# One shared-expert group's gate and up products placed ahead of the routed experts, its down product behind them

## The chip, the cores and the metric

The kernel runs on one core of one Trainium2 chip. The metric is the time on the device in microseconds (us). Engines are named as in the profile: PE (TensorE, with PEld for its weight loads), DVE (VectorE), ACT (ScalarE), POOL (GpSimd), SP (SyncE, which issues most DMAs).

## The reference

A gated cross-attention layer followed by a mixture-of-experts layer, all in float32, for 16 sequences of 256 tokens with 128 features and 1601 context rows each:

```python
x = x + tanh(g_xattn[0]) * xattn(ctx, ctx, layernorm(x), Wk, Wv, bv, Wq, bq, Wo, bo)
x = x + tanh(g_ffn[0]) * ffn(layernorm(x), router_w, expert_gate, ..., shared_down)

def ffn(x):                       # x: 4096 tokens x 128
    logits = x @ router_w.T       # 8 experts, the best one is taken
    xs = x * sigmoid(max(logits))
    h = silu(xs @ gate[e]) * (xs @ up[e])          # 256 hidden features
    moe_out = h @ down[e]
    sh = silu(x @ shared_gate) * (x @ shared_up) @ shared_down
    return moe_out + sh
```

## The kernel before

The 4096 tokens are 32 tiles of 128 (`NT`). The attention goes sequence by sequence through a software pipeline (`over_batches`); while it runs, each sequence's tokens are normalized again and routed, and POOL writes each token's row to its place in `sorted_x` in HBM, a region for each expert (`scatter`, L475).

The shared expert works on 8 groups (`GROUPS`) of 4 tiles, 512 tokens. For a group `g` there are two gate products and two up products (`gate(g, c)`, `up(g, c)`, c = 0 and 1, one for each half of the 256 hidden features). Each is three matmuls of 512 columns (L1177 to L1179), for high and low parts of the operands. ACT makes the silu of a gate product (`wide_silu`, L659), DVE multiplies it with the up product (`wide_hidden`, L959) into `hid_wide[g % 2]`. Then PE makes the down product (`down(g)`, L1195), which needs both halves, and DVE adds it to `X` (`add_shared`, L965). Gate and up products lie in PSUM banks 1, 3 and 0, 2 of `ps_s`.

`FIRST` is 4: groups 0 to 3 are made between the attention and the routed experts, groups 4 to 7 behind these. In between, SP reads 39 sorted tiles (`NJ`) back, one by one (L335); the first read waits until all scattered rows have landed. PE turns a tile (`turn_sorted`, L1320), ACT keeps its high part (L685), DVE its low part (`stage_sorted`, L1009), and an item of the expert loop makes the gate and up products (L1345 to L1347, in banks 0 and 1 by turns), turns the hidden tile (L1360, banks 2 and 3) and makes the down product of the item two before (L1373). ACT and DVE make silu (L694) and product (L1019), DVE keeps the result (L1025) and POOL scatters it to `token_y` (L514). `over_items` runs the first 8 items and the last ones written out, those between in a loop of 8 items. While the last two items drain, PE also makes `gate(FIRST, 0)` and `gate(FIRST, 1)`.

Behind the experts PE makes the rest of groups 4 to 7. SP waits until all rows in `token_y` have landed and reads them back in four transfers (L361) into `y_token`, the buffer `probs_t_all`. POOL adds them to `X` for groups 0 to 3 (L521), DVE for groups 4 to 7 (`add_experts`, L1034); the last shared sums are at L1054. SP stores each group's result when it is ready (L370, L373).

All engines run their instructions in the written order and wait on semaphores; the order around the change is written out by hand.

## Time and profile before

| | us |
|---|---|
| median of 3 runs | 359.96 |
| lowest and highest | 359.86, 360.22 |
| the profiled execution | 360.36 |
| its span, first to last instruction | 358.6 |
| PE busy | 338.3 |
| DVE busy | 255.2 |
| ACT busy | 196.0 |
| POOL busy | 173.7 |

The time of the profiled execution includes 1.76 us outside the span. Times in the rows below count from the start of the span. "Granted clock" is the share of PE's full speed (2.4 GHz) that the chip gave it in a stretch; 0.50 is 1.2 GHz. The end of a matmul in the trace is when its result is there: in a row of them the next one starts before.

### The profile page before, as it was taken

Reading aid. Unit: us, or ns where it says so; the run is one execution under the profiler, and the core shown is the slowest. Engines: PE = TensorE matmul, PEld = TensorE weight load, DVE = VectorE, ACT = ScalarE, POOL = GpSimd, SP = SyncE. Lnnn points to the kernel's source line nnn. Section 1 sums busy time; section 2 is a strip of 40 time slices with the busy share of each in tenths; the row PEclk is TensorE's granted clock in tenths of the full one; section 3 lists DMA queues with packets and bytes.
Section 4 is the critical chain, followed back from the end, with each engine's and each line's share of the span. In section 5 each row is a group of like instructions: output and inputs, shape, how many; then the busy total and the mean of one; then the engine's idle time right before and its main releaser. Section 6 shows DMA issues by size and latency. Waiting matters only on the chain.

```text
span 358.6 us, 8801 instructions
## 1 busy us (share of the span) xinstructions
PE 338.3 (94%) x2320; PEld 297.1 (83%) x2321; DVE 255.2 (71%) x773; ACT 196.0 (55%) x514; POOL 173.7 (48%) x312
## 2 busy tenths in 40 slices
PE   5999999999999999999999999988986999999994
PEld 5779889889888897988988989968774888888784
DVE  2686877887888878878888687762792666676445
ACT  3354674865856748558477475466322555555320
POOL 7322033374575655745656524342660466666650
PEclk9899999999999999999999999999996999999999
DMA  6980532715516336165163361202232233322184
GB/s 209 325 249 3 184 89 95 230 53 191 159 72 227 91 136 212 36 205 156 71 223 86 117 186 42 82 7 71 71 90 51 68 84 84 88 85 75 46 319 150
DMA packets 45612, 44.98 MB, mean 125 GB/s; under 512 B 3088, under 2 KB 40096, under 8 KB 45584
## 3 DMA queue, kind: packets, MB, share of 16 engines
q1 hardware_dynamic: 43312, 39.97, 35.8%
q0 software_dynamic: 2272, 4.67, 3.9%
q8 instruction: 13, 0.21, 0.3%
q14 instruction: 15, 0.12, 0.1%
HBM read 36.87 MB, written 7.76 MB: 124 GB/s over the span
## 4 chain that ended last, share of the span: by engine, by line
PE 72%; ACT 8%; issue 7%; DVE 6%; POOL 4%; DMA 1%; ACTq 0%; DVEq 0%; POOLq 0%; SPq 0%
PE ps_s L1091 20%; PE ps_o L1127 16%; PE ps_s L1373 5%; ACT xn L548 4%; PE ps_s L1345 3%; DVE probs_t_all L762 3%; PE ps_s L1347 3%; PE ps_s L1346 3%; PE ps_s L1360 2%; PE ps_o L1141 2%; PE ps_q L1082 2%; PE ps_q L1104 2%; PE ps_q L1171 2%; PE ps_q L1164 2%; ACT less_max L574 2%
## 5 line engine op out<-in xcount | busy, mean ns | idle before, releaser
L1091 PE MATMUL ps_s<-q_t,ctx_raw 128*128 128x256 f32 x384 | 101.4, 385 | 0.5 <-DVE probs_t_all L762 0.3
L1127 PE MATMUL ps_o<-ctx_rows_all,probs_t_all 128*128 128x129 f32 (+1 forms) x832 | 99.8, 275 | 0.0
L1127 PEld LDWEIGHTS ps_o<-ctx_rows_all,probs_t_all 128*128 128x128 f32 (+1 forms) x832 | 97.9, 191 | 1.8 <-issue 0.3
L1091 PEld LDWEIGHTS ps_s<-q_t,ctx_raw 128*128 128x128 f32 x384 | 67.0, 192 | 6.6 <-issue 0.8
L557 ACT ACTIVATE probs_t_all<-probs_t_all 128x512 f32<-128x512 f32 x96 | 57.2, 636 | 2.9 <-DVE probs_t_all L762 2.9
L762 DVE TENSOR_TENSOR probs_t_all<-ps_s,less_max 128x512 f32<-128x512 f32 x96 | 58.6, 675 | 0.0
L475 POOL DMA_INDIRECT sorted_x<-xs,row_new x32 | 32.7, 1023 | 49.0 <-DVE row_new L831 42.4
L514 POOL DMA_INDIRECT token_y<-y_sorted,numbers x39 | 37.8, 968 | 34.0 <-DVE y_sorted L1025 19.0
L732 DVE TENSOR_TENSOR tops<-ps_s,tops 128x512 f32<-128x512 f32 x64 | 43.9, 686 | 9.4 <-PE ps_s L1091 8.1
L568 ACT ACTIVATE spread_max<-ident,neg_max 128x128 fp32r<-128x128 f32 x32 | 11.1, 394 | 42.5 <-DVE neg_max L752 42.5
L694 ACT ACTIVATE ctx_raw<-ps_s 128x256 f32<-128x256 f32 x39 | 14.9, 383 | 29.2 <-PE ps_s L1347 29.2
L1019 DVE TENSOR_TENSOR ctx_raw<-ps_s,ctx_raw 128x256 f32<-128x256 f32 x39 | 16.6, 425 | 16.2 <-ACT ctx_raw L694 16.2
L449 POOL TENSOR_TENSOR X<-X,b_vo 128x256 f32<-128x256 f32 (+1 forms) x16 | 11.7, 735 | 25.7 <-ACT xn L540 23.0
L1373 PE MATMUL ps_s<-ctx_rows_all,ctx_raw 128*128 x156 | 24.2, 278 | 0.0
L1373 PEld LDWEIGHTS ps_s<-ctx_rows_all,ctx_raw 128*128 128x128 f32 x156 | 20.8, 194 | 0.2
L1345 PE MATMUL ps_s<-w_gu_hi,x_hi 128*128 x39 | 19.8, 507 | 1.0 <-DVE ctx_raw L1019 0.6
L659 ACT ACTIVATE silu_wide<-ps_s 128x512 f32<-128x512 f32 x16 | 9.5, 598 | 15.8 <-PE ps_s L1179 15.8
L435 POOL TENSOR_TENSOR xn_lo<-xn_new,xn_hi 128x256 fp32r<-128x256 f32 (+1 forms) x16 | 11.7, 732 | 11.1 <-ACT xn_hi L593 11.0
L1346 PE MATMUL ps_s<-w_gu_lo,x_hi 128*128 x39 | 16.2, 414 | 0.0
L1347 PE MATMUL ps_s<-w_gu_hi,x_lo 128*128 x39 | 16.2, 414 | 0.0
L540 ACT ACTIVATE xn<-X,shift,rstd 128x128 f32<-128x128 f32 (+1 forms) x32 | 13.9, 482 | 3.9 <-POOL shift L418 3.9
L1360 PEld LDWEIGHTS ps_s<-ident,ctx_raw 128*128 128x128 f32 x78 | 11.2, 144 | 5.8 <-issue 0.8
(168 smaller groups left out, 652.5 us busy)
## 6 DMA issues: line engine op xcount, KB each, us to landing
ctx_raw<-ctx_t SPq DMA_DIRECT2D x16, 800.5 KB, 6.0
ctx_rows_all<-ctx_n SPq DMA_DIRECT2D x16, 768.0 KB
x_sorted<-sorted_x SPq DMA_DIRECT2D x39, 64.5 KB
w_raw<-expert_gu SPq DMA_DIRECT2D x8, 256.0 KB, 4.4
probs_t_all<-token_y SPq DMA_DIRECT2D x4, 512.0 KB, 5.1
out<-X SPq DMA_DIRECT2D x7, 256.0 KB, 2.3
X<-x SPq DMA_DIRECT2D x1, 1536.0 KB, 9.2
token_y<-y_sorted,numbers POOLq DMA_INDIRECT x39, 2.2
```

Source lines behind the costliest of these rows:

```text
L475: pool.indirect_dma_start(sorted_x[:, :], bass.IndirectOffsetOnAxis(row_new[par][:, t:t + 1], 0), xs[par][:, t, :], None).then_inc(scatter ...
L514: pool.indirect_dma_start(token_y[:, :], bass.IndirectOffsetOnAxis(numbers[:, j:j + 1], 0), y_sorted[j % DEPTH][:, :], None).then_inc(y_ou ...
L557: act.activation(probs_t[par][:, 2 * k:2 * k + 2, :, :], probs_t[par][:, 2 * k:2 * k + 2, :, :], ACT.Exp).then_inc(S["exp_done"], 1)
L732: dve.tensor_tensor(tops[:, :], ps_s[:, k * BANK:(k + 1) * BANK], tops[:, :], ALU.max).then_inc(S["max_step"], 1)
L762: dve.tensor_tensor(probs_t[par][:, 2 * k:2 * k + 2, :, :].rearrange("p c t q -> p c (t q)"), ps_s[:, k * BANK:(k + 1) * BANK].rearrange(" ...
L1091: last = pe.matmul(ps_s[:, c * T * 128:(c + 1) * T * 128], ctx_raw[par][:, c * 128:(c + 1) * 128], q_t[par][:, :], start=True, stop=True)
L1127: last = pe.matmul(ps_o[:, t * A:(t + 1) * A], probs_t[par][0:n, c, t, :], ctx_rows[par][0:n, c, :], start=(c == 0), stop=(c == KC - 1))
L1345: pe.matmul(ps_gu[j], x_hi[j][:, :], w_gu_hi[:, cols], start=True, stop=False)
L1346: pe.matmul(ps_gu[j], x_hi[j][:, :], w_gu_lo[:, cols], start=False, stop=False)
L1347: pe.matmul(ps_gu[j], x_lo[j][:, :], w_gu_hi[:, cols], start=False, stop=True).then_inc(S["gu_done"], 1)
L1360: last = pe.transpose(ps_ht[1 - j][:, c * 128:(c + 1) * 128], hid[1 - j][:, c * 128:(c + 1) * 128], ident[:, :])
L1373: last = pe.matmul(ps_y[j][:, 0:D], hid_t[j][:, c, :], w_down[:, bass.ds((e * FC + c) * D, D)], start=(c == 0), stop=(c == FC - 1))
```

## The change

The gate and up products of group 4 are made ahead of the experts, behind `down(3)`; their silus and DVE products follow there on ACT and DVE. PE waits for the latter before the first expert item, since the experts use the same PSUM banks. The gate products in the last two items are now those of group 5. Behind the experts PE first makes `down(4)`, then the up products of group 5, then groups 6 and 7 as before.

```diff
@@ act
-            for g in range(3, FIRST):
+            for g in range(3, FIRST + 1):
                 wide_silu(g, 0)
                 wide_silu(g, 1)
@@
             over_items(act, NJ, item)
-            for g in range(FIRST, GROUPS):
+            for g in range(FIRST + 1, GROUPS):
                 wide_silu(g, 0)
                 wide_silu(g, 1)
@@ dve
             add_shared(FIRST - 1)
+            wide_hidden(FIRST, 0)
+            wide_hidden(FIRST, 1)
@@
-            wide_hidden(FIRST, 0)
-            wide_hidden(FIRST, 1)
             for g in range(FIRST + 1, GROUPS - 1):
@@ pe
             down(FIRST - 1)
+            for c in range(FC):
+                gate(FIRST, c)
+                up(FIRST, c)
@@
-                    gate(FIRST, 0)
+                    gate(FIRST + 1, 0)
@@
-                    gate(FIRST, 1)
+                    gate(FIRST + 1, 1)
@@
             pe.wait_ge(S["wide_added"], FIRST)
+            pe.wait_ge(S["wide_hid"], FC * (FIRST + 1))
             over_items(pe, NJ, item)
 
             wait(pe, "hid_t_ready", NJ)
             wait(pe, "y_kept", NJ)
-            up(FIRST, 0)
-            up(FIRST, 1)
-            for g in range(FIRST + 1, GROUPS):
+            down(FIRST)
+            up(FIRST + 1, 0)
+            up(FIRST + 1, 1)
+            for g in range(FIRST + 2, GROUPS):
                 gate(g, 0)
                 up(g, 0)
                 gate(g, 1)
```

## Rows read from the trace of the kernel before

**Rows 1.** The page's first part: busy us (share of the span), instructions

```profile
PE 338.3 (94%) x2320; PEld 297.1 (83%) x2321; DVE 255.2 (71%) x773; ACT 196.0 (55%) x514; POOL 173.7 (48%) x312
```

**Rows 2.** Table of stretches: from:to, its us, busy us of each engine

```profile
core 0: us, PE busy (x) PEld busy (x) DVE busy (x) ACT busy (x) POOL busy (x), PEclk, DMA share, GB/s
...
267.77:271.27 3.50, 0.00 (x1) 0.00 (x0) 1.13 (x2) 0.00 (x0) 0.00 (x0) 1.00 0.20 55
271.27:278.80 7.53, 6.86 (x23) 5.16 (x23) 2.58 (x11) 2.99 (x10) 0.00 (x0) 0.55 0.18 45
278.80:331.00 52.20, 51.59 (x342) 44.48 (x341) 35.26 (x136) 27.93 (x102) 31.94 (x33) 1.00 0.29 82
```

**Rows 3.** The chain that ended last, ahead of the experts: start, us, what

```profile
266.21 2.96 DMA sorted_x<-xs,row_new
269.38 1.85 DMA x_sorted<-sorted_x
```

**Rows 4.** Timeline at the join: start, us, engine, line, operation [idle before, releaser]

```profile
267.38 0.39 PE L1195 MATMUL ps_s<-w_down_shared,hid_more 128*128 128x128 f32 x2
...
271.27 0.33 PE L1320 MATMUL ps_q<-ident,x_sorted 128*128 128x128 f32 x1 [3.50 <-DMA x_sorted<-sorted_x]
...
272.14 0.29 DVE L1009 TENSOR_TENSOR x_lo<-ps_q,x_hi 128x128 fp32r<-128x128 f32 x1 [3.24 <-ACT x_hi L685]
...
272.75 0.79 PE L1345 MATMUL ps_s<-w_gu_hi,x_hi 128*128 x1 [0.40 <-DVE x_lo L1009]
```

**Rows 5.** Timeline behind the experts

```profile
337.03 0.47 PE L1177 MATMUL ps_s<-xn_hi,w_gu_hi 128*128 128x512 f32 x1 [0.49 <-issue]
...
350.57 0.69 DVE L959 TENSOR_TENSOR hid_more<-ps_s,silu_wide 128x512 f32<-128x512 f32 x1 [0.67 <-PE ps_s L1179]
...
351.17 1.28 DVE L1034 TENSOR_TENSOR X<-X,probs_t_all 128x512 f32<-128x512 f32 x2
...
353.22 1.29 DVE L1034 TENSOR_TENSOR X<-X,probs_t_all 128x512 f32<-128x512 f32 x2
```

**Rows 6.** Timeline, PE: first products of two sets of three that follow each other

```profile
337.80 0.40 PE L1177 MATMUL ps_s<-xn_hi,w_gu_hi 128*128 128x512 f32 x1
...
338.49 0.40 PE L1177 MATMUL ps_s<-xn_hi,w_gu_hi 128*128 128x512 f32 x1
```

**Rows 7.** Timeline, ACT: the silu of one gate product

```profile
336.13 0.60 ACT L659 ACTIVATE silu_wide<-ps_s 128x512 f32<-128x512 f32 x1 [0.27 <-PE ps_s L1179]
```

**Rows 8.** A pause of PE earlier on, in the timeline, and its stretch

```profile
235.82 0.44 PE L1164 MATMUL ps_q<-ident,xn 128*128 128x128 f32 x2 [0.95 <-ACT xn L548]
...
235.00:240.00 5.00, 3.63 (x21) 2.62 (x22) 3.13 (x10) 4.47 (x12) 0.79 (x2) 1.00 0.00 0
```

**Rows 9.** Timeline, PE: the fourth expert item and the start of the fifth

```profile
278.80 0.47 PE L1345 MATMUL ps_s<-w_gu_hi,x_hi 128*128 x1
...
279.34 0.39 PE L1347 MATMUL ps_s<-w_gu_hi,x_lo 128*128 x1
...
280.26 0.48 PE L1345 MATMUL ps_s<-w_gu_hi,x_hi 128*128 x1
```

**Rows 10.** Timeline, silu and product of one expert item at full clock

```profile
318.36 0.38 ACT L694 ACTIVATE ctx_raw<-ps_s 128x256 f32<-128x256 f32 x1 [0.68 <-PE ps_s L1347]
...
318.77 0.42 DVE L1019 TENSOR_TENSOR ctx_raw<-ps_s,ctx_raw 128x256 f32<-128x256 f32 x1 [0.24 <-ACT ctx_raw L694]
```

**Rows 11.** Table of stretches of 1 us near the start of the kernel

```profile
7.00:8.00 1.00, 0.20 (x2) 0.23 (x3) 0.36 (x3) 0.65 (x2) 0.22 (x2) 1.00 0.47 160
...
9.00:10.00 1.00, 1.00 (x7) 0.64 (x7) 0.00 (x0) 0.56 (x2) 0.23 (x1) 0.50 1.05 419
```

**Rows 12.** The transfers that read the expert results back (L361)

```profile
L361 SPq DMA_DIRECT2D probs_t_all<-token_y x4: 331/436/846, 340.4 to 342.1; - x4
...
DMA to landing us min/median/max: 3.6/5.1/6.6
```

**Rows 13.** Timeline, PE: an item's start before the loop turns, and the next

```profile
296.88 0.48 PE L1345 MATMUL ps_s<-w_gu_hi,x_hi 128*128 x1
...
298.89 0.50 PE L1345 MATMUL ps_s<-w_gu_hi,x_hi 128*128 x1 [0.28 <-DVE ctx_raw L1019]
```

## The prediction

> **What bounds the kernel now.** I read the page first: TensorE (PE) is busy for 94% of the span, the next engine for 71% [rows 1]. Any time given back must therefore come out of the few places where PE is idle or slow, so the second view is the table of stretches. It shows one such place between the end of the shared groups 0 to 3 and the experts: from 267.77 to 271.27 us PE's busy time is 0.00 of 3.50 us, and in the 7.53 us behind that the granted clock is 0.55 on average, that is, mostly the lower of PE's two levels, 1.2 instead of 2.4 GHz. In the experts behind it PE is busy for 51.59 of 52.20 us at a clock of 1.00 [rows 2].
>
> Third, the chain of waits says what ends the idle time. It is not PE's own work: the last rows of tokens go out to HBM from 266.21 us on (2.96 us to landing), then the first sorted tile is read back, issued at 269.38 us, 1.85 us [rows 3]. The timeline has the rest: the last product of `down(3)` begins at 267.38 us, PE turns the first tile at 271.27 us, its low half is done at 272.14 + 0.29 us, and the first expert product begins at 272.75 us [rows 4]. The 0.39 us of that row last until its result is there; the next product can begin some 0.2 us after it, at 267.6. So PE has no work for 271.27 - 267.6 = 3.65 us.
>
> Fourth, the timeline of the end. Behind the last expert item PE resumes at 337.03 us and runs shared products without a pause up to the last `down(7)`. The end is then set by VectorE (DVE): its last silu product begins at 350.57 us, released by PE, then the expert sums (two from 351.17 us on, two from 353.22 us on), the last two shared sums and the last stores [rows 5]. PE's `up(7, 1)` releases that chain; what makes it earlier makes the end earlier.
>
> **The change, part by part.**
>
> *Moved ahead of the experts: gate and up of group 4.* Each of the four is three products of 512 columns; from the start of one set of three to the next it is 338.49 - 337.80 = 0.69 us, 0.23 us a product [rows 6]. Four sets are 12 x 0.23 = 2.76 us. They start at 267.6 and end at about 270.4 us, 0.9 us before the first tile is there (271.27). Nothing that they wait for is late: they need the silus and products of group 3, and so does `down(3)`, which is over. They delay nobody on PE's queue but the load of four registers and the turning of the first tile, queued behind them. The register load has no duration of its own in the trace. From below it costs nothing, since PE's sequencer can run ahead of the array; from above it is no more than the 0.9 us that are left, which hide it. I take zero and keep 0.2 us for the range.
>
> *Moved on ScalarE (ACT) and DVE.* A silu is 0.60 us [rows 7], a product with it 0.69 us (the first row of DVE in [rows 5]). `gate(4, 1)` is done at about 267.6 + 9 x 0.23 + 0.16 = 269.85, its silu at 270.5; `up(4, 1)` is done at 270.5, and the DVE product at 271.3 us. In front of it on DVE stand the shared sums: DVE's 1.13 us of work at the start of the idle stretch, over at 267.77 + 1.13 = 268.9 us [rows 2]; behind it is queued the low half of the first tile, at 272.14 us. Slack 0.8 us. The wait added on PE (ten silu products made, before the first expert product, since both use the same PSUM banks) is met at 271.3 us, and what is queued behind it is the product at 272.75 us: slack 1.4 us. SyncE's (SP's) and GpSimd's (POOL's) queues are not touched, and no DMA moves. So the join's start stays where it is: the price ahead of the experts is zero, with the idle time as cover. Without that cover it would be the whole 2.76 us.
>
> *The clock at the join.* Before the drop PE did nothing for 3.65 us. Now it works to 270.4, and the idle piece is 0.9 us, with two turnings and short pauses until 272.75. At 234.9 us there is a pause of 0.95 us too [rows 8], and the clock stays at 1.00 there. I take it that the clock stays at 2.4 GHz. What that gives: an expert item at full clock takes 280.26 - 278.80 = 1.46 us, and the result of its last gate/up product is there 279.34 + 0.39 - 278.80 = 0.93 us after its start [rows 9]. The first item starts at 272.75 as now. Its result: 273.68; silu 0.38 and product 0.42 us [rows 10] with 0.03 us ahead of each: 274.54; the low half of tile 2, which DVE makes behind it, 0.29 us: 274.85; with 0.2 us to PE's next start (it is 272.75 - 272.43 = 0.3 us in [rows 4]) the third item begins at 275.05, and the fourth 1.46 us later at 276.5 us, where it begins at 278.80 now. Gain **2.3 us**. Bounds: zero if the clock falls as now, and 278.80 - 272.75 = 6.05 us at half clock, were they PE work without a wait, would become 3.0: 3.0 us at most.
>
> *The half speed could also come back later.* The other dip of the trace has no long idle piece: in 7 to 8 us PE is busy 0.20 us, and from 9 us on the clock is at 0.50, with several short pieces of work around it [rows 11]. So a thin stretch that is not idle can be enough, and what PE does in 270.4 to 273 us is thin (about 0.5 us of work before 272.75). The Trainium skill ("TensorE: Matmul & The Clock Gate", Part 1: The HAM clock gate) says that the point at which the clock changes varies from run to run of one kernel. By that rule this gain would differ from run to run; the three times of before lie only 0.36 us apart, so the trace speaks for a steady place.
>
> *Behind the experts.* Gates of group 5 take the place of those of group 4 in the last two items, at the same cost. Then `down(4)` needs only what is long there, and waits for the last expert result as `up(4)` did: PE resumes at the same 337.03 us. From here to the last `up(7, 1)` and the DVE product that it releases it is now 350.57 - 337.03 = 13.54 us [rows 5]. It loses the two up products of group 4, made ahead, and the two gate products of group 5, now in the items: 12 x 0.23 = **2.76 us**. The sums and silus keep their order against the products, so no new wait arises: `up(6, 0)` needs the DVE product of `up(5, 0)`, which PE made 1.4 us before (0.69 us of DVE).
>
> *What is late next at the end.* The expert sums need the rows read back. These four transfers are issued at 340.4 to 342.1 us and land 3.6 to 6.6 us later, so the last not after 348.7 us [rows 12]. They hang on the experts alone and don't move against them. DVE needs the last one at 353.22 now, and at 350.46 then: 1.76 us to spare. The third is needed at 351.17 - 2.76 = 348.4 us. It is issued before the fourth (at about 341.5, if the four are spread evenly), and with the median of 5.1 us it lands at about 346.6 us; were it as late as the fourth, 0.3 us would be lost. I take 0, with 0.3 for the range.
>
> *Loops.* PE's code in front of its loop grows by the 12 products and their weight loads. Where the loop turns, an item takes 298.89 - 296.88 = 2.01 instead of 1.46 us [rows 13], three times. Whether that moves with the code's place, no row shows; I bound it by half of 3 x 0.55 us on either side and take zero.
>
> **The sum.** The profiled execution took 360.36 us, its span 358.6, 1.76 us around it; it is 0.40 us above the median of the three runs. 360.36 - 2.3 - 2.76 = 355.3 us for such an execution, so **354.9 us** beside the median of 359.96 us.
>
> **Rivals.**
>
> *The clock falls all the same.* For it: the dip at 9 us after a thin, not an idle, stretch. Against it: no dip behind the pause at 234.9 us. The end still gains: 359.96 - 2.76 = 357.2 us if the whole 2.3 us stay lost, 356.0 if about half.
>
> *The read-back rows become the bound of the end.* It decides from 1.76 us of delay on of the last transfer, or 0.3 us of the third. For it: that stretch has PE, POOL and stores all at SBUF, and the stores of groups 4 and 5 now follow those of groups 0 to 3 directly. Against it: the landings above. If they came 2 to 3 us later, at most 1.2 us would be lost: 355.3 to 356.1 us.
>
> *Slower.* One mechanism: the clock falls not at the join but into the dense part of the experts, and stays down. In the dense part each microsecond at 1.2 GHz costs half of one, and the present cost at the join is won back first, so it decides from (2.3 + 2.76) x 2 = 10.1 us at half clock. At 14 us: 362 us. For it speaks only that the clock stayed low for most of the 7.53 us before; against it, that it rose again under dense work both times, and that the dense experts show 1.00 [rows 2].
>
> *It doesn't do what it says.* If something that no row shows kept PE from starting the group early (a queue, the table), the products would merely stand ahead of the first tile and push it: gain and loss cancel, 359.96 us. Nothing in the order of the queues speaks for it.
>
> **How the numbers follow.** Both gains whole, within the bounds of the loops and the small terms: 0.72. Clock lost wholly or half (355.7 to 357.3): 0.17. Rows read back bind: 0.05. Slower: 0.03. No effect: 0.03. The likeliest is 354.9 us. The range goes below by the loops' bound of 0.8 us (354.1) and above to the clock's rival with 0.2 us for the register load (357.4). About 0.2% is what a measurement can tell from no change. Faster 0.94, same 0.03, slower 0.03.
>
> **What would show it.** PE's gate and up products at 267.6 to 270.4 us; the first tile turned still at 271.3; the first expert product at 272.7 to 272.8; the granted clock at 1.00 behind it and the fourth item at 276.5. If that item is at 278.8, the clock's term is wrong. From the fourth item to PE's resumption after the experts: 58.2 us, as now. From there to the DVE product behind the last `up`: 10.8 instead of 13.5 us, with DVE not waiting for a DMA. A first tile turned after 271.6, or a DVE wait for the rows read back, would make the prediction wrong.

## The result, and the profile after

| | runs | median, us | lowest to highest, us | ratio to before [95%] |
|---|---|---|---|---|
| before | 11 | 359.94 | 359.09 to 360.27 | |
| with the change | 11 | 357.60 | 355.58 to 358.48 | 0.9932 [0.9914, 0.9951] |

The change is faster, by 2.3 us where 5.06 were forecast, and just above the range (354.1 to 357.4). The second thing to see is the spread: the kernel before stayed within 1.2 us, the changed one takes 2.9 us. Over all sets of runs below the contrast is smaller: 77 runs of the kernel before lie within 358.18 to 361.86 us (median 359.60, standard deviation 0.55 us), 28 of the changed one within 354.85 to 358.48 us (357.0 and 1.0 us). The profiled execution took 357.20 us, its span 355.4.

The page's first part, with the change:

```profile
PE 337.2 (95%) x2320; PEld 295.3 (83%) x2321; DVE 255.2 (72%) x773; ACT 195.9 (55%) x514; POOL 173.7 (49%) x312
```

The work is the same as in [rows 1], in a shorter span. The table of stretches, cut as in [rows 2]:

```profile
core 0: us, PE busy (x) PEld busy (x) DVE busy (x) ACT busy (x) POOL busy (x), PEclk, DMA share, GB/s
267.77:271.27 3.50, 2.89 (x14) 2.05 (x12) 2.48 (x4) 1.20 (x2) 0.00 (x0) 1.00 0.15 41
271.27:278.80 7.53, 6.37 (x34) 4.72 (x35) 3.80 (x16) 3.70 (x13) 0.07 (x1) 1.00 0.21 53
278.80:331.00 52.20, 50.97 (x332) 43.16 (x331) 34.40 (x132) 27.57 (x99) 31.87 (x33) 1.00 0.29 82
```

Where PE was busy for 0.00 us it now is for 2.89; behind it the granted clock is 1.00 instead of 0.55, and 34 products begin where 23 did. But in the experts PE is busy 50.97 instead of 51.59 us: it waits there, where it did not.

The timeline at the join, with the change (columns as in [rows 4]):

```profile
267.53 0.39 PE L1195 MATMUL ps_s<-w_down_shared,hid_more 128*128 128x128 f32 x2
267.67 0.47 PE L1177 MATMUL ps_s<-xn_hi,w_gu_hi 128*128 128x512 f32 x1
...
270.27 0.39 PE L1179 MATMUL ps_s<-xn_hi,w_gu_lo 128*128 128x512 f32 x1
...
270.76 0.69 DVE L959 TENSOR_TENSOR ctx_raw<-ps_s,silu_wide 128x512 f32<-128x512 f32 x1 [0.67 <-PE ps_s L1179]
271.48 0.33 PE L1323 MATMUL ps_q<-ident,x_sorted 128*128 128x128 f32 x1 [0.82 <-DMA x_sorted<-sorted_x]
...
272.96 0.50 PE L1348 MATMUL ps_s<-w_gu_hi,x_hi 128*128 x1 [0.48 <-DVE x_lo L1011]
...
276.87 0.48 PE L1348 MATMUL ps_s<-w_gu_hi,x_hi 128*128 x1
```

The twelve products stand where they were forecast, 267.67 to 270.5 us. PE still waits for the tile (0.82 us instead of 3.50 in [rows 4]), DVE's last product is over before the tile's low half is wanted, and the fourth item begins at 276.87 us instead of 278.80 [rows 9]. Up to here the forecast holds but for 0.4 us (it had the fourth item at 276.5): the tile came 0.2 us later, and the first three items take 3.91 us where the working gave 3.75. The gain is lost in two later places.

The first is in the experts:

```profile
284.62 0.49 PE L1348 MATMUL ps_s<-w_gu_hi,x_hi 128*128 x1
...
286.04 0.33 PE L1323 MATMUL ps_q<-ident,x_sorted 128*128 128x128 f32 x1 [0.24 <-DMA x_sorted<-sorted_x]
...
287.10 0.50 PE L1348 MATMUL ps_s<-w_gu_hi,x_hi 128*128 x1
```

This item takes 287.10 - 284.62 = 2.48 us, where one takes 1.46 [rows 9] and the same one takes 1.49 in the kernel before; PE waited for the tile that it turns in between. The chain of waits names the read:

```profile
282.08 3.92 DMA x_sorted<-sorted_x
```

It took 3.92 us, against 1.85 for the first tile.

The second place is the end (the timeline, as in [rows 5]):

```profile
347.31 1.27 POOL L521 TENSOR_TENSOR X<-X,probs_t_all 128x512 f32<-128x512 f32 x1
347.35 0.69 DVE L959 TENSOR_TENSOR hid_more<-ps_s,silu_wide 128x512 f32<-128x512 f32 x1 [0.67 <-PE ps_s L1179]
...
347.96 1.17 DVE L1036 TENSOR_TENSOR X<-X,probs_t_all 128x512 f32<-128x512 f32 x1
...
347.96 1.77 DVE L1036 TENSOR_TENSOR X<-X,probs_t_all 128x512 f32<-128x512 f32 x2
...
352.40 1.09 SPq L373 DMA_DIRECT2D out<-X  x2
```

DVE's last silu product (347.35) is ready to be followed by the expert sums, and the rows read back have landed: no DMA stands behind a DVE wait. But the first of DVE's sums takes 1.17 us; the second takes 1.77 - 1.17 = 0.60 us more, as the two of [rows 5] do. Beside the first runs POOL's last sum, 347.31 to 348.58 us. In the kernel before, POOL's four sums lay between 344.0 and 349.0 us and DVE's first one came at 351.17: they never met. From the last silu product to the issue of the last stores it is 352.40 - 347.35 = 5.05 us, where it was 355.13 - 350.57 = 4.56 us. The two lines of before that this rests on, beside [rows 5]:

```profile
344.02 5.02 POOL L521 TENSOR_TENSOR X<-X,probs_t_all 128x512 f32<-128x512 f32 x4 [5.06 <-DMA probs_t_all<-token_y]
...
355.13 1.09 SPq L373 DMA_DIRECT2D out<-X  x2
```

DVE's silu product at 347.35 runs beside the same sum of POOL's and still takes 0.69 us. It has one input in PSUM; the sums have both in SBUF.

The changed kernel was profiled three more times in the experiments, the kernel before once more. Here is the span of every profile that was taken, cut at the same five points of the program: first and fourth expert item, last (39th) item, last silu product of DVE, issue of the last stores. "Clock" is the granted clock in 274 to 277 us.

| kernel profiled | first item at | 1st to 4th | 4th to last | last to silu product | to last stores | to the end | clock |
|---|---|---|---|---|---|---|---|
| before | 272.75 | 6.05 | 53.63 | 18.14 | 4.56 | 3.47 | 0.50 |
| before, again | 272.59 | 5.81 | 53.61 | 18.13 | 4.56 | 3.00 | 0.50 |
| changed | 272.96 | 3.91 | 55.14 | 15.34 | 5.05 | 3.00 | 1.00 |
| changed, again | 272.86 | 3.88 | 54.11 | 15.35 | 5.56 | 3.24 | 1.00 |
| changed, third | 273.06 | 4.90 | 53.96 | 15.38 | 5.36 | 3.24 | 0.50 |
| changed, fourth | 272.91 | 3.85 | 53.84 | 15.39 | 5.24 | 3.07 | 1.00 |
| mean of the changed less mean of before | +0.28 | -1.79 | +0.64 | -2.77 | +0.74 | -0.10 | |

The last line adds up to -3.0 us of span. The forecast had -2.3 in the second column, -2.76 in the fourth and nothing elsewhere. So of 5.06 us some 0.5 are missing at the clock, and 0.28 + 0.64 + 0.74 = 1.66 us come back in three places that were put at nothing. And these places differ from one execution to the next, which widens the spread of the times. The medians differ by less than the sections, 2.6 us (359.6 and 357.0): both profiles of the kernel before show a long stretch at half speed at the join, which many of its other runs can't have had (see "The kernel before once more").

### The profile page after: what moved, and what is told of

It reads as the page before. It is cut to its first block, busy times and chain, and to the rows that moved or that the text cites. A ratio compares the mean times of both kernels' runs of the same rounds, so it can differ in the third digit from the quotient of the medians.

```text
span 355.4 us, 8802 instructions
## 1 busy us (share of the span) xinstructions
PE 337.2 (95%) x2320; PEld 295.3 (83%) x2321; DVE 255.2 (72%) x773; ACT 195.9 (55%) x514; POOL 173.7 (49%) x312
## 4 chain that ended last, share of the span: by engine, by line
PE 66%; DVE 9%; issue 8%; ACT 7%; POOL 4%; DMA 2%; SPq 2%; ACTq 0%; DVEq 0%; POOLq 0%
PE ps_s L1091 18%; PE ps_o L1127 16%; PE ps_s L1376 4%; DVE probs_t_all L762 4%; ACT xn L548 4%; PE ps_s L1348 2%; PE ps_s L1350 2%; PE ps_s L1349 2%; PE ps_o L1141 2%; PE ps_q L1104 2%; PE ps_s L1363 2%; ACT less_max L574 2%; PE ps_q L1082 2%; PE ps_q L1171 2%; PE ps_q L1164 2%
## 5 line engine op out<-in xcount | busy, mean ns | idle before, releaser
L1348 PE MATMUL ps_s<-w_gu_hi,x_hi 128*128 x39 | 18.9, 485 | 1.4 <-DVE x_lo L1011 0.9
L540 ACT ACTIVATE xn<-X,shift,rstd 128x128 f32<-128x128 f32 (+1 forms) x32 | 13.9, 482 | 4.2 <-POOL shift L418 4.2
L423 POOL TENSOR_SCALAR mv<-mv 128x2 f32<-128x2 f32 x16 | 3.5, 216 | 25.6 <-DVE mv L791 25.6
L548 ACT ACTIVATE xn<-X,shift,rstd 128x128 f32<-128x128 f32 (+1 forms) x32 | 13.8, 479 | 3.7 <-POOL shift L430 3.7
## 6 DMA issues: line engine op xcount, KB each, us to landing
x_sorted<-sorted_x SPq DMA_DIRECT2D x39, 64.5 KB, 1.8
```

The lines of the kernel that those rows point to most:

```text
L548: last = act.activation(xn2[par][:, t, :], X[:, b, t, :], ACT.Identity, bias=shift2[:, par, t:t + 1], scale=rstd2[:, par, t:t + 1])
L1348: pe.matmul(ps_gu[j], x_hi[j][:, :], w_gu_hi[:, cols], start=True, stop=False)
```

## The experiments

Each kernel was run beside the kernel before on the same chip. Times are medians with lowest, highest and number of runs. The theories, named here once for all expectations: **A**, tiles of sorted rows come too late for the items, because the experts begin earlier; **B**, PE's loop turns cost more, because its code moved; **P** (port), DVE's expert sums and POOL's lie beside each other at the end and slow each other; and the clock's gain is smaller or not always there: **C**, the stretch at half speed in the kernel before differs between executions; **D**, the thin stretch behind the moved products lets the clock fall in some.

### First: the two halves apart, the whole again, and the code moved

**The changed kernel once more.**

> The changed kernel once more, for a second profile and more times. In the first profile two stalls of PE stood in the first pass of the expert loop (an item took 2.48 us instead of 1.49), where the kernel before had none. Theory A, tiles late: with the clock at full speed the items come up 2.2 us earlier, while SP still reads one tile every 1.4 us with 1.85 us to landing, so any slower transfer stops PE; the place and size of the stalls then differ between profiles, and the times spread over 1 us or more, 355.6 to 358.5. Theory B, instruction fetch: PE's code moved by 24 instructions against the blocks in which instructions are fetched; the stall stands at the same item in each profile and is about 1 us. Either: about 357.5 us.

Measured: 356.81 us (355.90 to 357.46, 5 runs), ratio 0.9914 [0.9895, 0.9933] to 359.68. Its row in the table above: no late tile in this profile (4th to last 54.11 against 55.14), but 5.56 instead of 5.05 us at the end. So the first profile's late tile is not a fixed cost, and the end's is not a fixed size.

**The clock's half alone.** The kernel before, with twelve products in the gap whose result nobody reads; group 4 stays behind the experts:

```diff
             down(FIRST - 1)
+            for c in range(FC):
+                for bank, column in ((ps_gate[c], c * 128), (ps_up[c], FF + c * 128)):
+                    shared_product(bank, FIRST, column)
```

> The kernel before, with 12 products of 512 columns in PE's idle time ahead of the experts whose results nobody reads; group 4 is made behind the experts as before. It keeps the clock up and moves PE's loop in the code by the same 24 instructions as the change, and it gives nothing at the end. If the prediction's term for the clock were whole: 359.94 - 2.3 = 357.6 us. Theories A and B both say that most of it is lost again in the experts (1.5 us in the profile of the changed kernel): 358.5 to 359.5 us, with a spread over 1 us, and the fourth expert item at 276.9 us.

Measured: 358.27 us (358.05 to 360.17, 10 runs), ratio 0.9972 [0.9952, 0.9992]. In the profile the clock stays at 1.00, first to fourth item is 3.86 us instead of 5.93, and the end is 4.56 as before. The time lies between the two values that were expected (357.6 with the gain whole, 358.5 to 359.5 with most of it lost): the fourth item begins at 276.55 us, and of what was won the experts lose 0.38 us (54.00 for 53.62).

**The end's half alone.** The changed kernel without its twelve products in the gap; gate and up of group 4 are left out altogether:

```diff
             for c in range(FC):
-                gate(FIRST, c)
-                up(FIRST, c)
+                pe.sem_inc(S["gate_done"], 1)
+                pe.sem_inc(S["up_done"], 1)
```

> The changed kernel, but the 12 gate and up products of group 4 are left out ahead of the experts (its silus and sums work on what lies in PSUM). So PE idles at the join as before, the clock falls as before, and the end is that of the change. Theory A and B: the experts run as in the kernel before (58.2 us from the fourth item to PE's resumption behind them), and only the end's term is there: 359.94 - 2.76 = 357.2 us, less if the last expert sums wait for POOL or DMAs (0.5 us in the first profile), with the small spread of the kernel before. If the change of the end were worth less than predicted, this shows it: 358 us or more.

Measured: 357.63 us (356.91 to 358.62, 6 runs), ratio 0.9941 [0.9923, 0.9959]. Table of stretches (from:to, its us, busy us and count of PE, PEld, DVE, ACT, POOL, then PE's granted clock, DMA share, GB/s):

```profile
271.00:272.00 1.00, 0.65 (x2) 0.28 (x2) 0.00 (x0) 0.28 (x1) 0.00 (x0) 0.95 0.43 120
272.00:273.00 1.00, 0.35 (x2) 0.35 (x2) 0.70 (x4) 0.28 (x1) 0.00 (x0) 0.50 0.24 63
...
277.00:278.00 1.00, 1.00 (x5) 0.71 (x4) 0.32 (x2) 0.25 (x1) 0.00 (x0) 0.50 0.28 66
278.00:279.00 1.00, 1.00 (x7) 1.00 (x6) 0.54 (x2) 0.70 (x3) 0.00 (x0) 0.63 0.00 0
```

With PE idle in the gap the clock is at 0.50 to about 278.7 us, as before, and the first three items take 6.14 us. The two halves are separate and each is real: -1.4 and -2.05 us against 359.68, 3.5 together, where the forecast had 2.3 and 2.76. In the profiles the section at the join gains 2.07 of 2.3 us and the one behind the last item all of its 2.76; the losses lie behind them, 0.38 us in the experts of the first kernel, 0.18 us there and 0.80 us at the end in the second.

**PE's code moved.** The changed kernel with 12 of the 24 fillers in one place of an earlier stage:

```diff
                 if starting(b):
-                    idle(ps_o, 3 * FILL)
+                    idle(ps_o, 12)
```

> The changed kernel with 12 fewer filler products (and their 12 weight loads) at the very start, so that PE's expert loop lies at the same place in its code as in the kernel before. These fillers stand in a stretch where PE waits for DVE anyway. Theory B (place of the code): the stall in the first pass of the loop goes, about 355.3 to 355.9 us with a small spread. Theory A (tiles late): no difference, 357.2 to 357.8 us, spread over 1 us.

Measured: 357.47 us (355.86 to 361.29, 12 runs), ratio 0.9935 [0.9913, 0.9957], the same as the changed kernel. The four items at which the loop turns take 1.73, 2.02, 2.09 and 1.99 us, together 7.83; in before 1.73, 2.01, 2.07 and 1.86, together 7.67. As the cause of the first profile's stall of 1 us theory B falls: it stands at one item of one profile and is missing in the three others of the same code. For the turns themselves see below. What this run gave unasked is the best view of the end. Its timeline:

```profile
345.61 0.69 DVE L959 TENSOR_TENSOR hid_more<-ps_s,silu_wide 128x512 f32<-128x512 f32 x1 [0.67 <-PE ps_s L1179]
345.97 1.27 POOL L521 TENSOR_TENSOR X<-X,probs_t_all 128x512 f32<-128x512 f32 x1
346.21 1.57 DVE L1036 TENSOR_TENSOR X<-X,probs_t_all 128x512 f32<-128x512 f32 x1
347.20 1.72 POOL L521 TENSOR_TENSOR X<-X,probs_t_all 128x512 f32<-128x512 f32 x1
347.71 1.75 DVE L1036 TENSOR_TENSOR X<-X,probs_t_all 128x512 f32<-128x512 f32 x1
```

Here the rows came back later (POOL waited 6.70 us for them, instead of 5.00), so two sums of DVE's meet POOL's. They take 1.57 and 1.75 us for 0.69, POOL's takes 1.72 for 1.27, and from silu product to last stores it is 6.53 us for 4.56. The two engines take turns. POOL's third sum ends at 345.97 + 1.27 = 347.24 us, DVE's first at 347.78, 0.54 us later; then POOL's fourth ends at 348.92 and DVE's second at 349.46, again 0.54 us later. In all eight other profiles in which they meet, DVE's first sum ends 0.54 to 0.55 us behind POOL's last. So a sum of 0.68 us has only some 0.13 us of its time behind it when POOL's is over, however early it began, and the loss is the overlap less 0.13 us.

### Second: each suspect taken away

**POOL's sums left out** (the expert results of the groups that POOL adds):

```diff
-                pool.tensor_tensor(rows, rows, y_token[:, G * i:G * (i + 1), :], ALU.add).then_inc(S["pool_out_ready"], 1)
+                pool.sem_inc(S["pool_out_ready"], 1)
```

> The changed kernel without POOL's four sums at the end (the expert part of groups 0 to 3 is left out; POOL only signals, and SP stores these groups as they are). In the profiles with the change, DVE's first sum of two SBUF tensors took 1.17 to 1.75 us where it ran beside a sum of POOL, and 0.69 us elsewhere, and the last store was issued 5.05 to 6.53 us behind the last silu product, against 4.56 in the kernel before. Theory P (DVE and POOL keep each other waiting for SBUF): all four DVE sums take 0.69 us, the last store comes 4.56 us behind the silu product again, and the time falls by 0.5 to 2 us, to 355.5 to 356.7 us. Rival (the rows read back land late, or the stores are the bound): DVE's sums wait as before, and no more than 0.3 us is gained.

Measured: 355.96 us (355.21 to 359.37, 11 runs), ratio 0.9917 [0.9894, 0.9940]. The timeline of DVE at the end:

```profile
347.14 0.69 DVE L959 TENSOR_TENSOR hid_more<-ps_s,silu_wide 128x512 f32<-128x512 f32 x1 [0.67 <-PE ps_s L1179]
347.74 1.28 DVE L1036 TENSOR_TENSOR X<-X,probs_t_all 128x512 f32<-128x512 f32 x2
348.95 0.74 DVE L965 SCALAR_TENSOR_TENSOR X<-ps_s,g_tanh,X 128x512 f32<-128x512 f32 x1
```

Both sums together take 1.28 us again, as in [rows 5], and from silu product to last stores it is 4.56 us to the digit. The whole extra of the end hangs on POOL's sums. The time is within what was expected (355.5 to 356.7). The times alone would not show it: the clock fell in this profile, and its median is that of one set of the changed kernel itself (355.94, below).

**Eight tile buffers.** SP reads up to eight tiles of sorted rows ahead instead of four (the code that indexes the ring follows):

```diff
+    RING = 8
...
-        x_sorted = [sb(f"x_sorted{i}", [128, D + 1]) for i in range(DEPTH)]
+        x_sorted = [sb(f"x_sorted{i}", [128, D + 1]) for i in range(RING)]
...
-            for j in range(DEPTH):
+            for j in range(RING):
                 load_tile(sp.snap(first_rows[j], min_val=0, max_val=ROWS // 128 - 1), j)
```

> The changed kernel with eight buffers for the sorted tiles in place of four, so that SP reads up to eight tiles ahead. Theory A (a late tile stops PE in the experts): no item but those at the turns of the loop takes over 1.6 us, the fourth to the last item takes 53.6 us or less, and the median falls by 0.3 to 0.8 us. Rival (what is left is PE's own, its loop and its instruction fetch): 54 us as before and no difference in the time.

Measured: 355.41 us (354.65 to 359.21, 7 runs), ratio 0.9910 [0.9876, 0.9944]. 4th to last item 53.65 us, and no item but those at the turns of the loop is over 1.6 us, as expected. The changed kernel itself was not run on this chip; for that see the third part.

**POOL takes three of the eight sums, DVE five** instead of four and four (three of DVE's, not two, now follow its last silu product):

```diff
-    HALF_DONE = GROUPS // 2
+    HALF_DONE = 3
```

> The changed kernel with the expert sums shared out as three groups on POOL and five on DVE, in place of four and four. A sum takes POOL 1.28 and DVE 0.69 us. Theory P: POOL is done 1.28 us earlier, before DVE's sums begin or soon after, so DVE makes its sums at 0.69 us; it has one more to make. The last store comes about 5.2 us behind the last silu product whatever the landing of the rows, so the typical time falls a little, by 0 to 0.8 us, to 356.3 to 357.3 us, and the slow cases most. Rival: DVE is the bound by its own work: 0.7 us more, 358 us.

Measured: 356.49 us (355.32 to 357.40, 6 runs), ratio 0.9912 [0.9887, 0.9937]. The timeline:

```profile
343.27 3.79 POOL L521 TENSOR_TENSOR X<-X,probs_t_all 128x512 f32<-128x512 f32 x3 [5.34 <-DMA probs_t_all<-token_y]
...
347.35 1.89 DVE L1036 TENSOR_TENSOR X<-X,probs_t_all 128x512 f32<-128x512 f32 x3
```

POOL is done at 347.06, DVE's three sums take 0.63 us each, undisturbed. But there is one more of them: from silu product to last stores 5.17 us, 0.61 over 4.56. That is within what the meeting costs, so a fixed cost stands in place of one that varies. The median can't be told from those of the changed kernel's four sets (355.94 to 357.60).

**The kernel before once more.**

> The kernel before once more, for a second profile. The first gave the clock at half speed from 271.8 to 278.6 us and the fourth expert item at 278.8 us, at 360.36 us, above the median of its later times (359.7). Theory C: the length of the half-speed stretch differs between executions, so that the first profile overstated what a higher clock can give; then the fourth item starts at 276.9 to 278 us here, and the time is below 359.7 us. Rival: it is 278.8 us again, and the clock's term is 2.1 us in each execution.

Measured: 359.51 us; its row is in the table above. It agrees with the first in every section within 0.24 us, but for the time behind the last stores (0.47). Its fourth item begins at 278.40 us, not before 278 as theory C had it, and it is at half speed for some 6.8 us at the join, as in the first profile.

The clocks of the other runs speak for C all the same. The record has each run's granted clock, averaged over its span. In both profiles of the kernel before it is 0.984: some 11.5 us at half speed in all, 6.8 of them at the join. Of the 66 runs of this kernel that stood beside the experiments, 30 have 0.995, which is some 3.6 us in all. These can't have had the 6.8 us at the join. Their median is 359.30 us, that of the other 36 is 359.74. So the clock's cost differs between executions in the kernel before too, and the two profiles show its dear kind.

### Third: is it the depth, and does it add up

**The changed kernel a third time.**

> The changed kernel a third time, on the same chip as the next three, so that they can be compared with it directly: 356.8 to 357.6 us. In the profile: the clock stays up (in six of seven profiles with PE fed at the join it did), 3.9 us from the first to the fourth expert item, 53.7 to 55.1 us from there to the last, and a last store issued 5.1 to 6.5 us behind the last silu product.

Measured: 355.94 us (354.85 to 357.72, 6 runs), ratio 0.9903 [0.9878, 0.9928], below what was expected (356.8 to 357.6), and the clock fell where it was expected to stay up. The six times fall apart into 354.9 to 356.1 (four) and 357.6 to 357.7 (two), and the profiled one is of the second kind. Its table of stretches has a cause for part of it:

```profile
271.00:272.00 1.00, 0.33 (x1) 0.14 (x1) 0.60 (x1) 0.00 (x0) 0.00 (x0) 1.00 0.40 103
272.00:273.00 1.00, 0.33 (x1) 0.14 (x1) 0.35 (x2) 0.55 (x2) 0.00 (x0) 1.00 0.42 112
273.00:274.00 1.00, 0.94 (x3) 0.68 (x4) 0.35 (x2) 0.00 (x0) 0.00 (x0) 0.83 0.00 0
274.00:275.00 1.00, 1.00 (x4) 0.87 (x3) 0.32 (x1) 0.57 (x2) 0.00 (x0) 0.50 0.12 28
...
277.00:278.00 1.00, 1.00 (x10) 0.89 (x8) 0.36 (x3) 0.53 (x2) 0.00 (x0) 0.97 0.30 63
```

The clock falls here although PE has its twelve products: at about 273.7 us, behind the stretch in which it did 0.66 us of work in two, and it is back at 277.0. First to fourth item is 4.90 us, 1.0 more than with the clock up.

**Eight buffers in the kernel before** (the same edit).

> The kernel before with eight buffers for the sorted tiles. Theory A (tiles come late only since the change, as the items start 2 us earlier against SP's reads): at most 0.3 us better than the kernel before, 359.3 to 359.7 us. Rival (the deeper ring helps by itself, by a longer loop body in SP, whatever the change does): as much as it gave with the change, 1 to 1.5 us, 358.2 to 358.6 us.

Measured: 359.26 us (358.16 to 361.01, 12 runs), ratio 0.9993 [0.9979, 1.0007]. There the reads are in time anyway. But the eight buffers change something else, behind the last stores. SP issues these two, here and in the kernel before:

```profile
354.98 0.82 SPq L381 DMA_DIRECT2D out<-X  x2
```

```profile
355.13 1.09 SPq L373 DMA_DIRECT2D out<-X  x2
```

The second is issued 0.39 us behind the first instead of 0.75, and from the first one's issue to the end it is 2.61 to 2.67 us in all five profiles with eight buffers, 2.96 to 3.47 us in all twelve with four: 0.5 us less on average. In that stretch a transfer of 8 KB for the instruction queue starts in each of the twelve and in none of the five; that it is the cause was not tried.

**Eight buffers in the changed kernel, again.**

> The changed kernel with eight buffers again, now beside the changed kernel itself. Theory A: 0.5 to 1.5 us below it, 355.4 to 356.5 us, with no item over 1.6 us but at the turns of the loop. Rival: the first time was luck, no difference.

Measured: 355.36 us (355.14 to 356.67, 5 runs), ratio 0.9886 [0.9868, 0.9904]. Beside the changed kernel on the same chip (0.9903 [0.9878, 0.9928]) 0.6 us better, with intervals that overlap: the times don't settle it. And some 0.5 us of such a difference is the shorter stretch behind the last stores, which has nothing to do with late tiles.

**Eight buffers and three sums on POOL.**

> Both remedies: eight buffers for the sorted tiles, and three groups of the expert sums on POOL, five on DVE. Theories A and P: the last store issued 5.2 us behind the last silu product in each profile, 53.7 us from the fourth to the last item, about 355.0 to 355.6 us, and a smaller spread than the changed kernel. Rival: DVE's extra sum costs what the avoided waits give, 355.4 us as with the eight buffers alone.

Measured: 355.43 us (354.60 to 355.55, 5 runs), ratio 0.9883 [0.9863, 0.9902]. The spread is down to 0.95 us; the median is that of the kernel with eight buffers alone, as the rival had it.

### Fourth: the clock held up

**Fillers in the thin stretch.** The changed kernel with 28 small products (128 columns, results not read) around the turning of the first two tiles:

```diff
+            pe.wait_ge(S["wide_added"], FIRST - 1)
+            idle(ps_y[0], 14)
             for m in range(2):
                 turn_sorted(m, m, 0)
+                idle(ps_y[0], 7)
```

> The changed kernel with 28 small filler products (128 columns, bf16) in what is left of PE's idle time at the join: 14 ahead of the first tile, 7 behind each of the two turnings. Theory D (the thin stretch behind the moved products lets the clock fall in some executions, 1.1 us each time): the granted clock is 1.00 throughout, the fourth item starts at 276.6 to 277.0 us, and the median falls by 0.3 to 0.5 us against the changed kernel, with fewer times over 357 us. Rival (the fall has another cause): it still falls in some executions, no difference in times. If the fillers are in the way of the first tile, the first item starts 0.1 to 0.5 us later.

Measured: 356.04 us (355.87 to 358.54, 6 runs), ratio 0.9915 [0.9892, 0.9938]. The clock is at 1.00 at the join. That is one profile, with the one of all three together two; a fall in 3 of 11 without fillers could miss both by chance, so theory D is not settled. But this profile has a late tile, at another item than the first profile of the changed kernel. PE's timeline, and the chain of waits:

```profile
294.81 0.48 PE L1348 MATMUL ps_s<-w_gu_hi,x_hi 128*128 x1
...
296.20 0.33 PE L1323 MATMUL ps_o<-ident,x_sorted 128*128 128x128 f32 x1 [0.21 <-DMA x_sorted<-sorted_x]
...
297.55 0.49 PE L1348 MATMUL ps_s<-w_gu_hi,x_hi 128*128 x1 [0.39 <-DVE x_lo L1011]
```

```profile
292.43 3.72 DMA x_sorted<-sorted_x
```

The read took 3.72 us, and the item 2.74 us. It is one at which the loop turns and takes 2.16 to 2.27 us in the changed kernel, so the late tile costs some 0.6 us.

**The changed kernel a fourth time**, beside it.

> The changed kernel a fourth time, beside the other two: 356 to 357.6 us, spread 2 to 3 us.

Measured: 356.70 us (355.63 to 358.12, 6 runs), ratio 0.9927 [0.9906, 0.9949]. The fillers' kernel is 0.66 us below, with intervals that overlap.

**All three together: eight buffers, three sums on POOL, fillers.**

> Fillers, eight tile buffers and three groups on POOL together. If clock, late tiles and the shared port are all that took away the forecast gain: 354.6 to 355.3 us, spread under 1 us, 3.9 us from the first to the fourth item, 53.7 to 53.9 from there to the last, 5.2 us from the last silu product to the last store. What it is worse than 354.9 us by is the one more sum on DVE (0.65 us). If something else takes part, the spread stays at 2 us or more.

Measured: **355.03 us** (354.52 to 355.25, 4 runs), ratio 0.9872 [0.9858, 0.9886]. Its stretches at the join:

```profile
272.00:273.00 1.00, 0.89 (x9) 0.71 (x10) 0.59 (x4) 0.28 (x1) 0.00 (x0) 1.00 0.47 123
273.00:274.00 1.00, 1.00 (x6) 0.76 (x6) 0.12 (x2) 0.28 (x1) 0.00 (x0) 1.00 0.52 128
...
276.00:277.00 1.00, 1.00 (x10) 0.96 (x9) 0.57 (x3) 0.83 (x3) 0.00 (x0) 1.00 0.02 6
```

This version has the lowest median, 4.43 us under the kernel before on its chip and 1.67 us under the changed one, and the smallest spread, 0.73 us in four runs; its interval overlaps those of the other kernels with eight buffers. Its sections are 272.72, 3.85, 53.53, 15.39, 5.16 and 2.65 us. Against the mean of before that is -2.08 and -2.74 us in the two places of the forecast, +0.60 us at the end (the extra sum on DVE), -0.59 us behind the last stores (the eight buffers' own) and -0.04 us in the rest, -4.85 us of span in all. So of the 5.06 us that were forecast 4.8 are there. That 4.43 + 0.60 = 5.03 us comes nearer is luck: the 0.59 us were in no forecast.

### The sections of the other profiles

| kernel profiled | first item at | 1st to 4th | 4th to last | last to silu product | to last stores | to the end |
|---|---|---|---|---|---|---|
| products in the gap only | 272.69 | 3.86 | 54.00 | 18.14 | 4.56 | 3.15 |
| no products in the gap | 272.66 | 6.14 | 53.80 | 15.37 | 5.36 | 3.17 |
| code moved | 272.69 | 3.85 | 53.70 | 15.37 | 6.53 | 3.06 |
| no POOL sums | 273.02 | 4.91 | 53.85 | 15.36 | 4.56 | 3.20 |
| three sums on POOL | 273.65 | 3.86 | 53.87 | 15.36 | 5.17 | 3.39 |
| eight buffers | 273.04 | 3.85 | 53.65 | 15.36 | 5.29 | 2.61 |
| eight buffers, again | 273.00 | 4.91 | 53.84 | 15.38 | 5.15 | 2.62 |
| eight buffers, before | 272.77 | 5.87 | 53.63 | 18.14 | 4.57 | 2.62 |
| eight buffers, three sums | 272.72 | 3.90 | 53.85 | 15.39 | 5.17 | 2.67 |
| fillers | 272.93 | 3.88 | 54.29 | 15.38 | 5.26 | 2.96 |
| all three | 272.72 | 3.85 | 53.53 | 15.39 | 5.16 | 2.65 |

## Why the prediction was right and wrong

**Moved ahead of the experts: right.** The twelve products lie at 267.67 to 270.5 us, nothing waits behind them, and the two added silus and DVE's two products are over in time. The first item begins 0.28 us later on average. That is not from the products (with them but without the rest of the change it begins at 272.69); over all kernels its start scatters from 272.59 to 273.65 us with the landing of the rows, and no run attributes the rest.

**Behind the experts: right to the digit.** From the last item to the last silu product 15.37 us on average for 18.14, 2.77 less; the working gave 2.76. From PE's resumption (336.60) to that product 10.75 us; the forecast was 10.8.

**The clock at the join: right in its mechanism, wrong in being sure.** Where the clock stays up, first to fourth item is 3.85 to 3.91 us, so the gain is 2.1 us (5.93 - 3.87) over the two profiles of before, 0.2 less than worked out. But it doesn't always stay up: in profiles with work in the gap and no fillers it fell in 3 of 11 (no POOL sums, changed third, eight buffers again), and then cost 1.0 us of the 2.1, to 4.90 or 4.91 us. The prediction saw both halves of this, the thin stretch of [rows 11] and the sentence of the Trainium skill ("TensorE: Matmul & The Clock Gate", Part 1: The HAM clock gate) that the point varies from run to run. It then set the sentence aside, because three times of before lay close together. That was the wrong evidence: three times say little of the clock. It fell in all four profiles with an idle gap (3.65 us in [rows 4]), but in the 66 other runs of before it fell for a shorter time or not at all in 30. The traces with work in the gap agree with the rule: it fell in 3 of 11. So both sides of the difference vary, and the median gains less than 2.1 us: 1.4 us with the clock's half alone, of which the experts had taken back some 0.4. It was made a rival with a chance, one outcome for all runs, where it is a share of the executions.

**What is late next at the end: the step that failed.** The prediction looked at the landing of the rows, found 1.76 us to spare, and took 0. The landings were as forecast; in no profile does DVE wait for one. But the same landings release POOL's four sums, 1.25 us each, and those were done 2.1 us ahead of DVE's first in before (349.04 against 351.17). Moving DVE's up by 2.76 us puts them beside each other. Both ends of that are in the trace of before: POOL's 344.02 + 5.02 = 349.04 us against 351.17 - 2.76 = 348.4. What was missing was the question whether the two can run side by side at full speed, and they can't: 0.69 us become 1.17 to 1.75. With the 0.13 us found above, the overlap of 0.63 us gives 0.5 us of loss, and the first profile has 0.49. The cost in nine profiles with the early end and POOL's four sums (the changed kernel four times, no products, code moved, fillers, eight buffers twice) is 0.49 to 1.97 us, by when the rows came back. Without POOL's sums it is 0.00, and it is 0.00 or 0.01 in the four profiles where the end is not moved up. The Trainium skill ("SBUF — State Buffer", Who interferes with whom) states that a DVE instruction with two inputs in SBUF contends with a GpSimd instruction that reads SBUF; these sums are such instructions, and the trace agrees. POOL's sum was held up too where one of DVE's was under way (1.72 us for 1.27, code moved), and DVE's next sum paid for it.

**The loops' term, taken as zero: the second step that failed.** The forecast had 58.2 us from the fourth item to PE's resumption; in the first profile it is 336.60 - 276.87 = 59.73. Over the four profiles the experts took 0.64 us longer on average, from 0.2 to 1.5, within the bound of 0.8 us but not the zero that went into the sum. About 0.3 us of it lie at the four turns of the loop: together 7.66 to 7.67 us in before and 7.86 to 8.18 in the changed kernel. Most of that is the second turn, here in the first profile of the changed kernel, to be read against [rows 13]:

```profile
296.12 0.50 PE L1348 MATMUL ps_s<-w_gu_hi,x_hi 128*128 x1
...
298.39 0.49 PE L1348 MATMUL ps_s<-w_gu_hi,x_hi 128*128 x1 [0.41 <-DVE x_lo L1011]
```

It takes 2.16 to 2.27 us in the four profiles and 2.00 to 2.01 in before; in the two kernels in which the 24 instructions ahead of the loop are taken off again (code moved, no products) it takes 2.02. But the turns of these two come to 7.83 and 7.66 us together, so that the code's place decides all of it is not shown.

The other 0.35 us are items that took longer, most of it the one late tile. SP reads one tile in about 1.4 us, just under the 1.46 of an item; an item that starts 2 us earlier finds its tile with less lead. A read that takes 3.7 to 3.9 us instead of 1.9 is then late. Seen in 2 of 9 profiles with four buffers and the earlier start of the experts, and in none of four with eight. That depth is the remedy rests on these few counts and on the mechanism; the times don't show it, since they overlap and since eight buffers also shorten the stretch behind the last stores.

**The range.** It held 354.1 to 357.4, and the first set gave 357.6. Over four sets (28 runs) the changed kernel's median is 357.0, within it, with single runs from 354.85 to 358.48: the fault is less the bound than the belief that one number of the range would come true. Each of three small terms was weighed alone and taken as zero with a bound of 0.2 to 0.8 us; all three can only lose, so they add up (0.5 + 0.6 + 0.7 us on average, with 0.3 at the first item), and the middle should have lain near 357. Clock lost in whole or part was given 0.17 and the rows read back 0.05; of the first a part occurred, the second not at all, and the sums that meet were no rival of the prediction. Of the other rivals, slower and no effect, nothing was seen.

## What to carry to other kernels

When work is taken out of the chain that ends last, ask not only which data would be late next, but which instruction of another engine will now stand *beside* the one that moves up, and whether the two share a port: here that was in the trace of before, 2.1 us apart with 2.76 us to be gained. A wait in front of a stage absorbs whatever varies in it; take the wait away and the variation enters the time, so several terms with a lower bound of zero must be added at their middle, not dropped. And a profile of one execution names one of its outcomes. Several of them, cut at the same points, gave the sizes in this study; for the kernel before two were too few, and its other runs' clocks had to be read beside them.

## What the runs showed of the hardware that was not expected

- Two f32 sums of 128x512 from SBUF, one on DVE and one on POOL, at the same time: DVE's takes 1.17 to 1.75 us instead of 0.68 or 0.69, POOL's up to 1.72 instead of 1.27. They take turns: DVE's ends 0.54 to 0.55 us behind POOL's in all nine profiles in which they meet. DVE's silu product, with one input in PSUM, keeps its 0.69 us beside POOL's sum.
- TensorE's clock fell from 1.00 to 0.50 in 3 of 11 executions of the same stretch (twelve products, some 0.8 us of nothing, 0.66 us of work in the next two us), stayed at 1.00 in the others, and in both of two with 28 fillers of 128 columns. Where it fell, it did so when the dense work had already begun (273.7 us), and was back at 277.0 to 277.1. With the gap idle it fell in all four profiles, yet 30 of 66 further runs of the kernel before have too high a mean clock (0.995) for the 6.8 us at half speed that its profiles show.
- A read of one 64.5 KB tile takes 1.7 to 2.0 us as a rule, 2.5 once, and 3.7 to 3.9 us now and then. Both long ones coincide with a transfer of the instruction queue (table of DMA in the profile, share of the 16 DMA engines: 10.0% in 283 to 284 us, 9.3% in 293 to 294 us). But a transfer of that queue of the same 16 KB lies between 279 and 288 us in every one of the 17 profiles, in 16 of them without a late tile, so it does not make a tile late by itself.
- Behind the last stores the eight-buffer kernels end 0.5 us sooner (2.61 to 2.67 us against 2.96 to 3.47).
- The read-back of the expert rows, always the same bytes, releases POOL 5.97 to 7.67 us after the scatter of the last rows begins, and with that sets how far the two engines' sums overlap.
